# Attention and ternary-weight FFN on eight cores: another placing of weight-statistics loads, softmax reciprocals and first weight loads

**Profiler page.** The page is one execution under the profiler, slowest core; times in us unless marked ns, Lnnn a source line. Parts: engine busy times, 40 slices in busy tenths (PEclk is TensorE's granted clock), DMA queues, the critical chain, the costliest instruction groups (busy, mean ns, idle before and its releaser), DMA issues.

```text
span 3456.4 us, 49117 instructions; the slowest of 8 cores (3431.7 to 3456.4 us)
## 1 busy us (share of the span) xinstructions
PE 3236.3 (94%) x18148; PEld 1357.4 (39%) x18148; DVE 1503.2 (43%) x2067; ACT 919.3 (27%) x1021; POOL 308.7 (9%) x498
## 2 busy tenths in 40 slices
PE   5898899889999786999999999999999999999999
PEld 2433333233333221344444444444444444444444
DVE  3556656664666474122333333366666641111111
ACT  5354455445544455100222222100000000000000
POOL 0001100110111011000111111111111110000000
PEclk9899999999999897999999999999999999999999
DMA  8346665665566666431444444444444444323221
GB/s 226 75 115 160 161 149 130 158 159 118 148 167 164 139 169 129 131 104 60 178 177 166 178 171 172 152 174 169 175 180 175 168 159 152 110 95 110 95 77 52
DMA packets 203419, 496.57 MB, mean 144 GB/s; under 512 B 75184, under 2 KB 117040, under 8 KB 174384
## 3 DMA queue, kind: packets, MB, share of 16 engines
q1 hardware_dynamic: 148256, 308.61, 26.7%
q0 software_dynamic: 49888, 176.19, 20.6%
q10 hardware_dynamic: 5040, 8.62, 0.7%
HBM read 453.74 MB, written 57.41 MB: 148 GB/s over the span
## 4 chain that ended last, share of the span: by engine, by line
PE 76%; DMA 11%; DVE 5%; issue 4%; SPq 2%; ACT 1%; DVEq 0%; ACTq 0%; POOLq 0%
PE PP L704 35%; PE PP L723 18%; PE PP L673 6%; PE R L553 6%; PE R L560 4%; DMA GST<-w 4%; PE CX L622 3%; PE psA L595 2%; DMA rsm<-sum_d 2%; DMA SWP<-RAW 2%; SPq L322 1%; DVE gacc L920 1%; DMA sum_d<-SUMS 1%; DMA XB<-x 1%; ACT PB L502 1%
## 5 line engine op out<-in xcount | busy, mean ns | idle before, releaser
L704 PE MATMUL PP<-XNT,T 128*128 128x512 bf16 x5632 | 1215.9, 379 | 2.1 <-DVE SOUT L930 2.1
L704 PEld LDWEIGHTS PP<-XNT,T 128*128 128x128 fp8e4 x5632 | 550.9, 98 | 666.6 <-issue 2.6
L723 PE MATMUL PP<-W3R,HL 128*128 128x512 fp8e4 x2816 | 607.9, 379 | 1.1 <-DVE HIDS L963 1.1
L553 PE MATMUL R<-XNT,WQK 128*128 128x512 bf16 x2048 | 512.9, 397 | 4.1 <-DVE XNT L765 2.9
L502 ACT ACTIVATE PB<-psA,negm 128x1024 bf16<-128x1024 f32 x320 | 329.2, 1029 | 606.6 <-PE psB L595 587.7
L723 PEld LDWEIGHTS PP<-W3R,HL 128*128 128x128 bf16 x2816 | 275.5, 98 | 333.6 <-issue 1.6
L963 DVE TENSOR_TENSOR HIDS<-PP,SIG 128x512 bf16<-128x512 f32 x176 | 121.7, 691 | 620.5 <-PE PP L704 620.5
L519 ACT ACTIVATE SIG<-PP 128x512 bf16<-128x512 f32 x176 | 105.1, 597 | 1021.5 <-PE PP L704 1021.5
L502 ACT ACTIVATE PB<-psB,negm 128x1024 bf16<-128x1024 f32 x320 | 326.9, 1022 | 0.0
L622 PE MATMUL CX<-PB,VB 128*32 128x512 bf16 (+3 forms) x2560 | 187.6, 370 | 134.3 <-DVE SUMS L840 104.4
L553 PEld LDWEIGHTS R<-XNT,WQK 128*128 128x128 bf16 x2048 | 188.9, 101 | 302.8 <-issue 132.0
(11 more groups left out here) (76 smaller groups left out, 1761.6 us busy)
## 6 DMA issues: line engine op xcount, KB each, us to landing
WST<-w SPq DMA_DIRECT2D x176, 1024.0 KB, 5.9
GST<-w POOLq DMA_DIRECT2D x176, 512.0 KB, 5.9
hid_d<-HIDS POOLq DMA_DIRECT2D x176, 128.0 KB, 2.6
HL<-hid_d SPq DMA_DIRECT2D x7, 2816.0 KB, 12.8
XB<-x SPq DMA_DIRECT2D x16, 1024.0 KB, 12.6
WQK<-wqk POOLq DMA_DIRECT2D x32, 512.0 KB, 9.3
SWP<-RAW SPq DMA_DIRECT2D x512, 32.0 KB, 3.1
RB<-rec_d SPq DMA_DIRECT2D x128, 128.0 KB, 4.5
```

Of the source, the lines that this page charges most:

```text
L553: t = e.matmul(bank[:, :], WQK[p % 2][:, w + dt * 128:w + dt * 128 + 128], XNT[:, dt * L + n * 512:dt * L + n * 512 + 512], start=(dt == 0 ...
L704: t = e.matmul(PP[u % 4][:, w * 512:(w + 1) * 512], T8[ht % 2][:, c:c + 128], XNT[:, dt * L + lb * 512:dt * L + lb * 512 + 512], start=(dt ...
L723: return e.matmul(PP[n % 4][:, q * 512:(q + 1) * 512], HL[j % 3][:, h * 256 + (lt % 2) * 128:h * 256 + (lt % 2) * 128 + 128], W3R[:, o:o + ...
```

**Timings so far.**

| what | value |
|---|---|
| time, median of 3 | 3465.27 us |
| profiled execution, its own time | 3457.97 us |
| its span (slowest of 8 cores) | 3456.4 us |
| PE busy | 3236.3 us (94%) |
| DVE busy | 1503.2 us (43%) |
| ACT busy | 919.3 us (27%) |

**Computes.**

```python
xn = _layernorm(x, axis=-1)                       # x: (8, 2048, 2048) f32
s = attn(xn)    # q, k, v, o projections 2048x2048; 32 heads of 64; rotation of q and k; causal softmax
g = _silu(ffn(xn))
x = x + s * g

def _quantize(w):
    gamma = jnp.mean(jnp.abs(w))
    return jnp.clip(jnp.round(w / (gamma + EPS)), -1.0, 1.0)
def _bitlinear(x, w):
    return jnp.matmul(x, _quantize(w).T)
# ffn: x1 = _bitlinear(x, w1); x2 = _bitlinear(x, w2)      w1, w2: (5632, 2048)
#      _bitlinear(sigmoid(x1) * x2, w3)                    w3: (2048, 5632)
```

**Patch.** The pieces of w1 and w2 get a third place in SBUF, which is also that of the second buffer of squares (SQ1); q's and k's squares then share one buffer from pair 1 on, and the square of k's first piece is computed after the maximum over q. The pieces are spread over all 16 pairs: 4 in pair 0, 12 in pair 1, 7 in pairs 4 and 8, 8 in pairs 12 and 15, 13 in each of the others. Before, they stood in 16 of 20 steps of pairs 1-3, 5-7, 9-11, 13 and 14. The reciprocal of a block's sums moves from 6 to 8 steps after the block's end, its store and the load of RB by two steps, the scaling from 10 to 13 steps, the context's store from 11 to 14. In the first stage the weights of q and k are loaded ahead of V's, V's after the first normalised tile, the rotation table after 6 and the second pair's weights after 12; V's ten first items come with row tiles 5 to 14 instead of 1 to 10, and the rotations later.

```diff
--- before.py
+++ after.py
@@ -70,8 +70,8 @@
     PRE[_lt] = []
     if _lt >= 1 and _lt % 4 == 0:
         PRE[_lt] += _item("q", 0, _lt // 4 - 1) + _item("k", 0, _lt // 4 - 1)
-    if 1 <= _lt <= 10:
-        PRE[_lt] += _item("V", 0, _lt - 1)
+    if 5 <= _lt <= 14:
+        PRE[_lt] += _item("V", 0, _lt - 5)
 PRE[LT - 1] += (_item("q", 0, 3) + _item("k", 0, 3) + _item("V", 0, 10, ("nq", 0)) + _item("V", 0, 11, ("nk", 0))
                 + _item("V", 0, 12, ("b1", 0)) + _item("V", 0, 13, ("b2", 0)) + _item("V", 0, 14)
                 + _item("V", 0, 15))
@@ -126,9 +126,10 @@
             ROTS[_s + 2].append(RING[_r])
 
 GAM = {}
-for _s in range(NS):
-    if (_s // SPP) % 4 and _s % SPP not in (9, 13, 16, 17) and len(GAM) < NG:
-        GAM[_s] = len(GAM)
+for _p in range(NP):
+    _n = {0: 4, 4: 7, 8: 7, 12: 8, 15: 8}.get(_p, 13 if _p != 1 else 12)
+    for _k in range(_n):
+        GAM[_p * SPP + (_k * 20 + 10) // _n if _p else 16 + _k] = len(GAM)
 assert len(GAM) == NG
 
 
@@ -238,7 +239,7 @@
     CTXS = [at(f"CTXS{i}", [128, 512], F32, o) for i, o in enumerate((172032, 174080, 153600))]
     SUMS = [at("SUMS0", [128, 512], F32, 176128), sums1]
     RB = at("RB", [128, 512], F32, 178176)
-    GST = [at(f"GST{i}", [128, 1024], F32, 180224 + i * 4096) for i in range(2)]
+    GST = [at(f"GST{i}", [128, 1024], F32, o) for i, o in enumerate((180224, 184320, 200704))]
     TAB = at("TAB", [128, 2 * L], BF16, 188416)
     SQ = [at(f"SQ{i}", [128, L], BF16, 196608 + i * 4096) for i in range(2)]
 
@@ -282,7 +283,7 @@
     l_cb, l_cf, l_bq, l_bv, l_bo, l_x = sem("l_cb"), sem("l_cf"), sem("l_bq"), sem("l_bv"), sem("l_bo"), sems("l_x", 5)
     l_wqk, l_wv, l_wo = sems("l_wqk", 2), sem("l_wv"), sem("l_wo")
     l_tab0, l_tab, l_swp, l_g = (sem("l_tab0"), sem("l_tab"), sems("l_swp", 4),
-                                        sems("l_g", 2))
+                                        sems("l_g", 3))
     l_ctx, l_st, l_hl, l_hlf = sems("l_ctx", 3), sems("l_st", 3), sems("l_hl", 3), sem("l_hlf")
     l_xt, l_s = sems("l_xt", 4), sems("l_s", 2)
     h_1, h_2, h_3, h_4 = sems("h_1", 2), sems("h_2", 2), sems("h_3", 2), sems("h_4", 2)
@@ -331,6 +332,8 @@
             b = BLOCK_END.get(s - 3)
             if b is not None:
                 e.wait_ge(v_sev, b + 1)
+                if b >= 2:
+                    e.wait_ge(h_2[b % 2], 16 * (b // 2))
                 e.dma_start(out=sum_d.ap()[b % 2:b % 2 + 1, :].rearrange("a (g c) -> (a g) c", g=4),
                             in_=bass.AP(SUMS[b % 2], 0, [[32 * 512, 4], [1, 512]])).then_inc(h_1[b % 2], 16)
             b = BLOCK_END.get(s - 4)
@@ -340,12 +343,14 @@
                     e.wait_ge(v_ra, b - 1)
                 e.dma_start(out=bass.AP(rsm, (b % 2) * 16, [[32, 128], [4, 4], [1, 4]]),
                             in_=bass.AP(sum_d, (b % 2) * 2048, [[4, 128], [512, 4], [1, 4]])).then_inc(h_2[b % 2], 16)
-            b = BLOCK_END.get(s - 7)
+            b = BLOCK_END.get(s - 9)
             if b is not None:
                 e.wait_ge(v_rcp, b + 1)
+                if b >= 2:
+                    e.wait_ge(h_4[b % 2], 32 * (b // 2))
                 e.dma_start(out=bass.AP(rec_d, (b % 2) * 1024, [[4, 128], [512, 2], [1, 4]]),
                             in_=bass.AP(rec, (b % 2) * 8, [[16, 128], [4, 2], [1, 4]])).then_inc(h_3[b % 2], 16)
-            b = BLOCK_END.get(s - 8)
+            b = BLOCK_END.get(s - 10)
             if b is not None:
                 e.wait_ge(h_3[b % 2], 16 * (b // 2 + 1))
                 if b >= 1:
@@ -354,7 +359,7 @@
                     e.dma_start(out=RB[h * 64:h * 64 + 64, :],
                                 in_=bass.AP(rec_d, (b % 2) * 1024 + h * 512, [[0, 64], [1, 512]])
                                 ).then_inc(h_4[b % 2], 16)
-            b = BLOCK_END.get(s - 11)
+            b = BLOCK_END.get(s - 14)
             if b is not None:
                 e.wait_ge(v_scl, b + 1)
                 p, qb = b // 4, b % 4
@@ -414,7 +419,7 @@
                 e.wait_ge(p_s, 2 * NS)
                 load_stage(0)
                 load_stage(1)
-            if k == 9:
+            if k == 17:
                 e.wait_ge(v_scl, 4 * NP)
                 load_stage(2)
             if k >= 4 and k % 4 == 0 and k // 4 + 2 < 8:
@@ -564,9 +569,10 @@
             elif kind in ("nq", "nk"):
                 m = kind[1]
                 e.wait_ge(v_sq, PIECE[m, p, 3] + 1)
+                sq = SQ[m == "k" and p == 0]
                 for lb in range(4):
                     t = e.matmul(bank[lb * 32:lb * 32 + 32, :], blk,
-                                 SQ[m == "k"][:, lb * 512:(lb + 1) * 512], start=True, stop=True)
+                                 sq[:, lb * 512:(lb + 1) * 512], start=True, stop=True)
                 t.then_inc(p_ring, 1)
             elif kind == "b1":
                 e.wait_ge(l_cf, 16)
@@ -764,6 +770,12 @@
                 src = bass.AP(pT[2 * (t % 2) + hf], 0, [[1024, 128], [128, 8], [1, 128]])
                 e.tensor_copy(dst, src).then_inc(v_xnt, 1)
 
+        def square(kind, p, n):
+            e.wait_ge(v_ring, USE[kind, p, n] + 1)
+            sq = SQ[kind == "k" and p == 0]
+            e.tensor_tensor(sq[:, n * 512:(n + 1) * 512], RAW[:, rot_cols(kind, n)],
+                            RAW[:, rot_cols(kind, n)], ALU.mult).then_inc(v_sq, 1)
+
         def ring_out(r):
             kind, p, n = RING[r]
             bank = R[BANK[r]]
@@ -776,9 +788,8 @@
                     e.wait_ge(v_rot, PIECE[kind, p - 1, n] + 1)
                 e.tensor_scalar(RAW[:, rot_cols(kind, n)], bank[:, :], bqk[:, b:b + 1], None, ALU.add
                                 ).then_inc(v_ring, 1)
-                e.wait_ge(v_ring, r + 1)
-                e.tensor_tensor(SQ[kind == "k"][:, n * 512:(n + 1) * 512], RAW[:, rot_cols(kind, n)],
-                                RAW[:, rot_cols(kind, n)], ALU.mult).then_inc(v_sq, 1)
+                if p == 0 or (kind, n) != ("k", 0):
+                    square(kind, p, n)
             elif kind == "V":
                 if n == 0:
                     e.wait_ge(l_bv, 16 * (p + 1))
@@ -791,6 +802,9 @@
             elif kind in ("nq", "nk"):
                 i = int(kind == "nk")
                 e.tensor_reduce(nmx[:, i:i + 1], bank[:, :], AX.X, ALU.max).then_inc(v_ring, 1)
+                if kind == "nq" and p >= 1:
+
+                    square("k", p, 0)
             elif kind == "b1":
                 e.tensor_reduce(mx[:, :], bass.AP(bank, 0, [[512, 1], [128, 2], [16, 2], [32, 4]]),
                                 AX.X, ALU.max).then_inc(v_ring, 1)
@@ -822,7 +836,7 @@
                             ).then_inc(v_rot, 1)
 
         def block_steps(s):
-            b = BLOCK_END.get(s - 10)
+            b = BLOCK_END.get(s - 13)
             if b is not None:
                 e.wait_ge(h_4[b % 2], 32 * (b // 2 + 1))
                 if b >= 2:
@@ -838,7 +852,7 @@
                 if b >= 2:
                     e.wait_ge(h_1[b % 2], 16 * (b // 2))
                 e.tensor_copy(SUMS[b % 2][:, :], SM[:, :]).then_inc(v_sev, 1)
-            b = BLOCK_END.get(s - 6)
+            b = BLOCK_END.get(s - 8)
             if b is not None:
                 e.wait_ge(h_2[b % 2], 16 * (b // 2 + 1))
                 if b >= 2:
@@ -894,9 +908,9 @@
                 turned(t - 1)
                 for r in ends_of(PRE[t - 1]):
                     ring_out(r)
-            if t in (7, 11, 15):
-                rotate("q", 0, (t - 7) // 4)
-                rotate("k", 0, (t - 7) // 4)
+            if t in (11, 13, 15):
+                rotate("q", 0, (t - 11) // 2)
+                rotate("k", 0, (t - 11) // 2)
         turned(LT - 1)
         late = ends_of(PRE[LT - 1])
         for r in late[:4]:
@@ -916,8 +930,8 @@
                 rotate(*piece)
             if s in GAM:
                 c = GAM[s]
-                e.wait_ge(l_g[c % 2], 16 * (c // 2 + 1))
-                e.tensor_reduce(gacc[:, c:c + 1], GST[c % 2][:, :], AX.X, ALU.add, apply_absolute_value=True
+                e.wait_ge(l_g[c % 3], 16 * (c // 3 + 1))
+                e.tensor_reduce(gacc[:, c:c + 1], GST[c % 3][:, :], AX.X, ALU.add, apply_absolute_value=True
                                 ).then_inc(v_gam, 1)
 
         e.wait_ge(l_bo, 16)
@@ -938,8 +952,8 @@
                 e.wait_ge(p_th, 1)
                 threshold(SM[:, 0:2], 0, 2)
                 e.wait_ge(v_th, 2)
-            if n in (10, 12):
-                quantise((n - 10) // 2)
+            if n in (16, 18):
+                quantise((n - 16) // 2)
 
         for ht in range(HT):
             tiles = [k for k in TILES_OF[ht] if STAGE[k][0] != "g3"]
@@ -1008,18 +1022,20 @@
             e.tensor_tensor(rt[:, :], pr[:, :], half[:, :], ALU.pow).then_inc(o_rt, 1)
 
         def load_g(c):
-            if c >= 2:
-                e.wait_ge(v_gam, c - 1)
+            if c >= 3:
+                e.wait_ge(v_gam, c - 2)
             src = (w1_in, w2_in)[c // (2 * HT)]
```

(23 more changed lines are left out.)

**Predicted.** Before the output projection TensorE has the most work and loses time to VectorE's late bank copies. Gains of 55, 10 and 10 us, minus 5, make 70 us: 3395 us, range 3358 to 3442.

**Outcome.** The edit cost 1.4% of the run time.

| | before | after |
|---|---|---|
| fastest to slowest undisturbed execution | 3453.85 to 3465.27 us | 3509.28 us (profiled execution) |
| ratio of the times, 95% interval | | 1.0136 (1.0092 to 1.0179) |
| span of the profiled execution, slowest core | 3456.4 us | 3507.7 us |
| PE busy | 3236.3 us | 3252.3 us |

The kernel became 1.4% slower. The other three executions of the changed kernel (3946 to 3959 us) had cores at a much lower clock on one die, so the comparison uses the single undisturbed one; on the undisturbed die of the other three the slowest core took 3500 to 3525 us, which agrees with it.

What follows compares the result with a forecast made beforehand.

Steps and rivals of the forecast that it cites:

- VectorE's waits for the staged pieces delay TensorE, and three places and fewer pieces a pair remove them, 5 us a pair.: Before the output projection: more time per w1/w2 load ends VectorE's late bank copies; 5 us over eleven pairs, 55 us.
- another 10 us in pairs 12 to 14: Pairs 12 to 14, before the output projection: a further gain of 10 us from the staged w1 and w2 pieces.
- an undisturbed pair of 72 to 73 us: Estimated pair time without disturbance, from the first pairs of each group of four, against 79.3 us a pair measured.
- Reciprocal and scaling wait two and three steps longer, which covers the round trips: Row sums' way back through memory: later steps cover round trips up to 14 us; VectorE had waited 44.0 us.
- x comes sooner, 10 us.: At the start: x no longer shares the queue with V's weights; 10 us gained, one x load showing 24.42 us.
- Pairs 4, 8, 12 and 15 lose 5 us in all to pieces behind big loads.: These pairs, till then free of pieces, get some behind big weight loads in GpSimd's queue; minus 5 us.
- The strongest way to the other side: 3500 us, the swaps end the waits.: Queued pieces stall VectorE some 20 us in pairs 4, 8, 12, 15; others gain nothing; about 3500 us; slower 0.04.

**Why the prediction was wrong.**

The main cause of the measured outcome: the later reciprocals and scaling. With only these steps put back the changed kernel took 0.989 of the time before; with them, 1.0136. The difference, 2.5% or 85 us of 3465, is what they cost there, and alone on the kernel before they cost 1.84%.

How they cost it: SyncE issues the swaps of q and k, and the stores and loads of the sums' round trip, in one program order. Two steps later means that the load of the reciprocals, RB, stands in steps 1, 9 and 11 of a pair directly ahead of swaps; before, only those in steps 9 and 13 did. In step 1 the swaps were issued on time, but behind RB and beside the loads of weights and pieces they landed in 10.3 us, against 4.9 before and 5.8 with the steps put back. The place behind RB doesn't do this in every case: in the two kernels with the later steps and the old placing of the pieces, the swaps followed RB after 6.2 and 3.9 us (medians, issue to issue) instead of 2.4 and landed in 5.8 and 6.2 us.

In step 11 the load of RB had to wait for a scaling that VectorE does in step 12 (in the pair looked at until 446.3 us, with the piece ready at 442.5), and the swaps behind it with it; before, no load of RB had to wait for a scaling of a later step, and SyncE's wait for it was 2.2 us in all, against 38.2. This second place is slow in every kernel with the later steps: k's third piece took 12.1 us to its rotation, and 14.2 with the later steps alone, against 7.7 before.

VectorE, also in order, then stood 205.7 us in the rotation instead of 30.7, and TensorE 91.2 us for masks instead of 29.6.

Moving the loads of RB by one more step, to steps that have no swaps in pairs 0 to 11, and nothing else, brought the ratio to 0.9979: 1.6 of the 2.5%. It also gave the reciprocals' store a step more to land: SyncE's waits for it fell from 147.1 to 16.1 us (103.6 in the kernel before, so most of that wait is older than the change). How the 1.6% divides between that wait, the wait for the scaling and the place in the queue was not separated. Cutting RB to a sixteenth of its bytes gave 3477 us in two executions, some 30 us less than the changed kernel's 3509.28, so the bytes are the smaller part of it. The rest of the 2.5% was not taken apart either; with the loads of RB one step later RB is still loaded early in a pair, in step 2 (counted from 0), and the scaling waited 84.7 us for it. There VectorE's waits for the swaps and for RB together fell only from 223.9 to 205.6 us, while the kernel became some 54 us faster, so how much of the time goes through these waits is argued here and not shown; that the later steps cost the time is shown.

The Trainium skill, "DMA: Bandwidth & Descriptors", section "Queues, rings and completion order", says that each DMA engine takes turns between queues and takes the descriptors of one queue in the order of its ring. In the changed kernel the landing times agree: the swaps behind RB in SyncE's queue took 10.3 us, and 7.1 us when they were put ahead of it. The order alone doesn't make the 10.3 us: with the old placing of the pieces, where the swaps came a few us longer after RB, they took 5.8 and 6.2 us.

Point by point:

- "VectorE's waits for the staged pieces delay TensorE, and three places and fewer pieces a pair remove them, 5 us a pair." Right for the pairs that had pieces. The waits fell from 86.2 to 6.1 us, and with the steps put back the pairs 1 to 11 other than 4 and 8 took 74.7 us instead of 79.6. But the sum counted eleven such pairs and another 10 us in pairs 12 to 14; of pairs 1 to 11 only nine had pieces before, and pairs 12 to 14 lost 4 us with the steps put back. The size came from an undisturbed pair of 72 to 73 us, read off the first pairs of each group of four, and that reading doesn't carry it: before, pairs 0, 4, 8 and 12, without pieces, took 70.2, 79.3, 77.9 and 72.9 us, and pairs 1, 5 and 9, with pieces, 73.2, 72.2 and 76.2 us. So the 5 us were met partly by luck.
- "Reciprocal and scaling wait two and three steps longer, which covers the round trips": counted as a gain, with no cost. This is the step that failed. The waits for the sums did fall, from 44.0 to 14.7 us, but the prediction priced only the wait of VectorE, not what the moved loads would stand ahead of, and wait for, in SyncE's program. It was taken for a gain; it is a cost of 85 us.
- "x comes sooner, 10 us." Right in size: over the eight cores the pairs began 9.5 us earlier (medians; 13.6 us on the two profiled cores, at 157.76 us). That V's weights out of the queue did it is not shown: single loads of x did not land faster, and the rotations of the first stage were moved in the same change.
- "Pairs 4, 8, 12 and 15 lose 5 us in all to pieces behind big loads." Too small. With the steps put back pairs 4 and 8 took 82.8 us against 78.6, some 8 us for the two; with everything changed they took 92.0 us.
- "The strongest way to the other side: 3500 us, the swaps end the waits." The time and the name of the wait were right. The reason given there, pieces queued behind weights, was not: VectorE waited 6.1 us for pieces in all, and with the old pieces and the later steps the kernel took 1.0167 of the time before. So that the time was near the measured one is in part luck.

The sum with the measured terms, for the changed kernel without the later steps: 12 us from the start (its pairs begin at 159.28 us), 9 x 4.9 = 44 us from the ordinary pairs, less 8 us in pairs 4 and 8 and 4 us in pairs 12 to 14 (74.6 us a pair against 73.3), makes 44 us, where 38 were measured (1.1% of 3468.13 us). The later steps take 85 us, and some 47 us are lost in all.

**What to carry to other kernels.**

When a step of a round trip is moved later so that its wait disappears, list where all its transfers come to stand in the program of the engine that issues them, what stands right behind each, and whether what each has to wait for now comes in a later step than before: here one step more or less for one load was worth 1.6%. A load that must wait for a buffer or for an earlier store to land holds back every transfer behind it in that program, also those that are due. And read a change with several parts by undoing one part: the placing of the pieces and the start were worth 1.1% here, under a loss more than twice as large.

**What the runs showed of the hardware.**

The landing time of RB at a pair's start hardly followed its size. At the pairs' starts, beside the loads of q's and k's weights, RB took 11.0 us with 128 KB a transfer and 9.7 us with one sixteenth of it (medians of pairs 1 to 11), while the median of all RB loads before was 4.5 us. The Trainium skill, "DMA: Bandwidth & Descriptors", section "Bandwidth", calls transfers under 64 KB descriptor-dominated; only the narrow transfers, 8 KB, are under that bound, so the difference of 1.3 us doesn't contradict it and doesn't test it. What else was under way counted for more: with the later steps alone on the kernel before, full-size RB took 3.4 to 4.7 us at the starts of pairs 1, 5 and 9, where the pair ahead summed no pieces of w1 and w2, and 6.0 to 12.0 us at the other starts. The swaps that had no RB ahead of them, with the steps put back, still took 5.8 us there, and in the kernel before 4.9 us, but 1.9 to 2.3 us at the starts of pairs 1, 5 and 9 (medians of each start).

TensorE's granted clock went with these short waits. In the stretch from 520 to 560 us it was 1.00, full speed throughout, with TensorE busy 39.98 of 40 us before the change, and 0.90 with it busy 35.10 after; over the whole span the slowest core's mean was 0.971 before, 0.964 after and 0.975 with the steps put back. TensorE's busy time rose by 16 us (3236.3 to 3252.3) for the same 18148 matmuls, about a third of the 51 us between the two spans.
